# Last projection, logits and rows by channel tile, another opening, numerators' own terms added by accumulating transfers, and another order of four engines

### What does this kernel compute?

```python
def _bi_wkv(r, k, v, w, u, time_emb):
    tf = sigmoid(sum(time_emb, axis=-1))[:, None, None]
    decay = exp(-exp(w))[None, :] * (0.5 + 0.5 * tf[:, :, 0])
    ek = exp(minimum(k, 30.0)); ekv = ek * v
    # nf, df: forward scans of ekv, ek with a = a * decay + x; nb, db: backward
    euk = exp(minimum(u + k, 30.0))
    num = nf + nb - ekv + euk * v
    den = df + db - ek + euk
    return sigmoid(r) * (num / maximum(den, 1e-08)) * (0.8 + 0.2 * tf)

inp = silu(x @ W_in + b_in)
decay = sigmoid(x @ W_decay + b_decay + decay_bias)
gate = sigmoid(x @ W_gate + b_gate)
state = decay * state + (1 - decay) * inp            # scan over the tokens
x2 = x + (gate * states) @ W_out + b_out
probs = softmax(second_wkv(x2) @ Wg); the two best experts of each token, 640 slots each
```

### What does the change do?

Own terms of the numerators: two GpSimd additions for each unit become one accumulating transfer from one on-chip buffer to another. Opening: the first input is loaded first and in two halves, the small vectors are loaded from ScalarE's queue, the sigmoid of the time embedding becomes Exp and a reciprocal, the last own bias moves to ScalarE, x is copied later, and the first three gate tiles of the first sequence begin with half of their input. Last sequence: the output projection goes by output tile; residual, sigmoid, second output, logits and row transposes follow it by channel tile, with the logits in another PSUM bank. The lists of calls of PE, ACT, DVE and POOL are in another order. Cut to its core (the reordered middle of the lists is left out for PE and ACT):

```diff
-    x2_bank = lambda b, i: ps_to[:] if b < B - 1 or i % 2 == 0 else ps_f[:]
-    r2_bank = lambda b, i: ps_to[:] if b < B - 1 else ps_x[:] if i == 3 else ps_mm[:, i, :]
+    x2_bank = lambda b, i: ps_to[:] if b < B - 1 else ps_mm[:, 1 + i % 2, :]
+    r2_bank = lambda b, i: ps_to[:] if b < B - 1 else (ps_to[:], ps_f[:], ps_mm[:, 0, :], ps_x[:])[i]
...
-        sp.dma_start(vec_cond[:], cond.rearrange("b d -> (b d)").partition_broadcast(P)).then_inc(s_vec, 16)
-        for n, vector in ((W1C, w1c), (W2C, w2c), (U1C, u1c), (U2C, u2c), (BIN, b_in), (BGATE, b_gate),
-                          (BOUT, b_out), (BDEC, b_decay), (DBIAS, decay_bias)):
-            sp.dma_start(vec_rows[n * CT:(n + 1) * CT, :], vector.rearrange("(t p) -> t p", p=P)).then_inc(s_vec, 16)
-        load_f(0)
+
+        for h in range(2):
+            half = slice(h * C // 2, (h + 1) * C // 2)
+            sp.dma_start(f_rows[:, :, half], fside[0].rearrange("(i p) c -> p i c", p=P)[:, :, half]).then_inc(s_f_in if h else s_f_half, 16)
         load_x(0)
         sp.wait_ge(s_f_tp, CT)
         load_f(1)
-        load_w(0)
-        load_w(1)
-        load_w(2)
+        for n in range(4):
+            load_w(n)
+        sp.dma_start(wg[:], Wg.rearrange("(t p) e -> p t e", p=P)).then_inc(s_w, 16)
         sp.wait_ge(s_x_tp, CT)
         load_x(1)
-        load_w(3)
-        sp.dma_start(wg[:], Wg.rearrange("(t p) e -> p t e", p=P)).then_inc(s_w, 16)
         sp.wait_ge(s_template, 2)
         clear_slots(1, NE // 2)
         sp.wait_ge(s_f_tp, 2 * CT)
...
-            for i in range(2):
-                last = g.tensor_tensor(sums[r][:, i, 0], sums[r][:, i, 0], eukv[:, r, i], ALU.add)
-            last.then_inc(s_own, 1)
+            pool.dma_start(sums[r][:, :, 0], eukv[:, r], accum_op=ALU.add).then_inc(s_own, 16)
 
         def newton(u):
             r = u % 2
             pool.wait_ge(s_rec, u + 1)
             for i in range(2):
                 g.tensor_tensor(sums[r][:, i, 1], sums[r][:, i, 1], euk[:, r, i], ALU.mult)
-            pool.wait_ge(s_own, u + 1)
+            pool.wait_ge(s_own, 16 * (u + 1))
...
-        ek_products(0, 1)
         products(0)
         products(1)
+        ek_products(0, 1)
         own_add(0)
+        ek_products(1, 0)
         newton(0)
-        ek_products(1, 0)
         own_add(1)
         ek_products(1, 1)
+        products(2)
         newton(1)
-        products(2)
         own_add(2)
...
+        def gate_begin(k):
+
+            if k == 0:
+                pe.wait_ge(s_r1_half, 1)
+            m, e = GATE_TILES[k]
+            for dt in range(2):
+                nc.tensor.matmul(ps_mm[:, k % 3, :], wm[:, m, dt, e * P:(e + 1) * P], ratio_of(0, 0)[:, dt],
+                                 start=(dt == 0), stop=False)
+
...
-            for dt in range(CT):
+            for dt in range(2 if b == 0 and k < 3 else 0, CT):
...
+        def project_tile(e):
+            b = B - 1
+            for dt in range(CT):
+                if e == 0:
+                    pe.wait_ge(s_y, CT * b + dt + 1)
+                    pe.wait_ge(s_gates, CT * B)
+                last = nc.tensor.matmul(bank(e), wm[:, 3, dt, e * P:(e + 1) * P], z_gate[:, dt, :],
+                                        start=(dt == 0), stop=(dt == CT - 1))
+            last.then_inc(s_wo, 1)
+
+        def logits_tile(ct):
+            if ct == 0:
+                pe.wait_ge(s_num, 2 * len(UNITS))
+            pe.wait_ge(s_r2, B + ct)
+            if ct == 0:
+
+                nc.tensor.matmul(last_logit.rearrange("p i e -> p (i e)"), ident[:], zeros[:], start=True, stop=False)
+            for i in range(TT):
+                last = nc.tensor.matmul(last_logit[:, i, :], sig[:, ct, i * P:(i + 1) * P], wg[:, ct, :],
+                                        start=False, stop=(ct == CT - 1 and i == TT - 1))
+            if ct == CT - 1:
+                last.then_inc(s_logit, 1)
+
+        def r2_tile(ct):
+            if ct == 0:
+                pe.wait_ge(s_x2, CT * (B - 1) + 2)
+                pe.wait_ge(s_ev_x2, TT * (B - 1))
+                pe.wait_ge(s_ev_r2, TT * (B - 1))
+                pe.wait_ge(s_k, CT * B)
+            pe.wait_ge(s_r2, B + ct)
+            for i in range(TT):
+                last = nc.tensor.transpose(r2_bank(B - 1, i)[:, ct * P:(ct + 1) * P], sig[:, ct, i * P:(i + 1) * P], ident[:])
+            last.then_inc(s_to_r2, 1)
+
         def logits(b):
 
             pe.wait_ge(s_r2, b + 1)
...
+            if b >= 1:
+                pe.wait_ge(s_dest, b)
...
         pe.wait_ge(s_w, 16 * 5)
+        gate_begin(0)
+        gate_begin(1)
+        transpose_x(1, 3)
+        gate_begin(2)
         gate(0, 0)
         gate(0, 1)
...
-        project(3)
+        project_tile(1)
         places(2)
+        project_tile(2)
+        project_tile(3)
+        r2_tile(0)
+        logits_tile(0)
         x2_row(3, 0)
+        logits_tile(1)
+        logits_tile(2)
+        logits_tile(3)
+        r2_tile(1)
+        r2_tile(2)
+        r2_tile(3)
         x2_row(3, 1)
         x2_row(3, 2)
+        places(3)
         x2_row(3, 3)
-        logits(3)
-        r2_row(3, 0)
-        r2_row(3, 1)
-        r2_row(3, 2)
-        r2_row(3, 3)
-        places(3)
         pe.wait_ge(s_dest, B)
...
             act.wait_ge(s_x2, CT * (b + 1))
-            act.wait_ge(s_r1, min(b + 2, B))
-            if b == B - 1:
-                act.wait_ge(s_to_r2, TT * b)
-                act.wait_ge(s_logit, b)
+            act.wait_ge(s_r1, b + 2)
             a.activation(sig[:], xT[:, b % 2], ACT.Sigmoid).then_inc(s_sig2, 1)
+
+        def sigmoid_tile(ct):
+            act.wait_ge(s_x2, CT * (B - 1) + ct + 1)
+            if ct == 0:
+                act.wait_ge(s_r1, B)
+                act.wait_ge(s_to_r2, TT * (B - 1))
+                act.wait_ge(s_logit, B - 1)
+            a.activation(sig[:, ct], xT[:, (B - 1) % 2, ct], ACT.Sigmoid).then_inc(s_sig2, 1)
 
...
-            act.wait_ge(s_to_r2, TT * b + i + 1)
+            act.wait_ge(s_to_r2, TT * b + (i + 1 if b < B - 1 else TT))
...
-        act.wait_ge(s_setup_v, 1)
+        act.dma_start(vec_cond[:], cond.rearrange("b d -> (b d)").partition_broadcast(P)).then_inc(s_vec, 16)
+        for n, vector in ((W1C, w1c), (W2C, w2c), (U1C, u1c), (U2C, u2c), (BIN, b_in), (BGATE, b_gate),
+                          (BOUT, b_out), (BDEC, b_decay), (DBIAS, decay_bias)):
+            act.dma_start(vec_rows[n * CT:(n + 1) * CT, :], vector.rearrange("(t p) -> t p", p=P)).then_inc(s_vec, 16)
+        act.wait_ge(s_setup_v, 3)
         setup = Steps(act, s_setup_a, 0)
         setup.do(a.activation(ew[:], vec[:, W1C:W2C + 1, :], ACT.Exp))
         setup.do(a.activation(ew[:], ew[:], ACT.Exp, scale=-1.0))
-        act.wait_ge(s_setup_v, 5)
-        setup.do(a.activation(tf[:], tf[:], ACT.Sigmoid))
-        act.preload_act_table_set("natural_log_exp_and_others")
-        copy_x(0, 0)
+        act.wait_ge(s_setup_v, 6)
+        setup.do(a.activation(tf[:], tf[:], ACT.Exp, scale=-1.0))
         f_tile(0, 0)
-        copy_x(0, 1)
         f_tile(0, 1)
         ek_exp(0, 0)
         f_tile(0, 2)
-        copy_x(0, 2)
-        f_tile(0, 3)
-        copy_x(0, 3)
-        ek_exp(0, 1)
         act.wait_ge(s_setup_v, SETUP_MD2)
         setup.do(a.activation(own_bias[:, 0:B * 2 * CT], one_md2[:], ACT.Ln))
+        a.activation(own_bias[:], own_bias[:], ACT.Identity, scale=-1.0, bias=cap_k[:]).then_inc(s_consts, 1)
         act.wait_ge(s_consts, 2)
         own(0)
+        f_tile(0, 3)
+        own(1)
         first_sums(0)
-        own(1)
+        ek_exp(0, 1)
+        f_tile(1, 0)
+        copy_x(0, 0)
+        f_tile(1, 1)
...
-        sigmoid_x2(3)
+        sigmoid_tile(0)
+        sigmoid_tile(1)
+        sigmoid_tile(2)
+        sigmoid_tile(3)
         exponentials()
         x2_row(3, 0)
+        r2_row(3, 0)
+        r2_row(3, 1)
+        probabilities(3)
+        r2_row(3, 2)
+        r2_row(3, 3)
         x2_row(3, 1)
         x2_row(3, 2)
         x2_row(3, 3)
-        r2_row(3, 0)
-        r2_row(3, 1)
-        r2_row(3, 2)
-        r2_row(3, 3)
-        probabilities(3)
 
         act.wait_ge(load_sems[0], 32)
...
-        setup.mark(v.tensor_reduce(tf[:], vec_cond.rearrange("p (b d) -> p b d", b=B), AX.X, ALU.add))
+        setup.do(v.tensor_reduce(tf[:], vec_cond.rearrange("p (b d) -> p b d", b=B), AX.X, ALU.add))
+
+        setup.mark(v.tensor_scalar(tf[:], tf[:], -80.0, None, ALU.max))
         setup.mark(v.tensor_tensor(bdec[:], vec[:, BDEC], vec[:, DBIAS], ALU.add))
         dve.wait_ge(s_setup_a, 3)
+
+        setup.do(v.tensor_scalar(tf[:], tf[:], 1.0, None, ALU.add))
+        setup.do(v.reciprocal(tf[:], tf[:]))
...
-        dve.wait_ge(s_setup_a, 4)
-        v.tensor_scalar(own_bias[:], own_bias[:], -1.0, CAPV, ALU.mult, ALU.add).then_inc(s_consts, 1)
-
...
+        def first_half():
+            dve.wait_ge(s_sig1, 1)
+            dve.wait_ge(s_ratio, unit_no(0, 0, 0) + 1)
```

(270 more changed lines are left out.)

125 lines of the change are left out of this document (62 added, 63 removed).

### What does the profiler show before the change?

How to read it: one execution, slowest core, us unless ns; L and a number is a source line. 1 busy time by engine, 2 the same in 40 slices (tenths; PEclk the granted TensorE clock), 3 DMA queues, 4 the chain that set the end, 5 groups by cost and what they waited for, 6 DMA issues and landing times.

```text
span 1174.6 us, 16917 instructions
## 1 busy us (share of the span) xinstructions
PE 1037.9 (88%) x5022; PEld 819.8 (70%) x5023; DVE 679.7 (58%) x942; ACT 528.4 (45%) x842; POOL 320.7 (27%) x248
## 2 busy tenths in 40 slices
PE   2239997896998399999999999999999999999994
PEld 1114444444455389988999899889898888999893
DVE  2899999899997333343334333455555344333553
ACT  5756576656553223333333333444544334333543
POOL 2688573764676400003000200020303002000302
PEclk8559998997987599999999999999999999999997
DMA  4980110020222432226123522363644425111721
GB/s 162 330 249 0 36 52 20 37 108 1 73 108 85 161 129 88 78 80 152 71 71 113 120 71 71 119 147 110 211 143 136 143 71 151 71 71 74 222 71 21
DMA packets 62878, 124.25 MB, mean 106 GB/s; under 512 B 4710, under 2 KB 4746, under 8 KB 62856
## 3 DMA queue, kind: packets, MB, share of 16 engines
q1 hardware_dynamic: 54200, 106.86, 26.2%
q0 software_dynamic: 8656, 17.13, 7.2%
HBM read 91.99 MB, written 35.22 MB: 108 GB/s over the span
## 4 chain that ended last, share of the span: by engine, by line
PE 60%; issue 2%; ACT 1%; DVEq 1%; DVE 1%; POOL 0%; ACTq 0%; POOLq 0%
PE ps_y L1445 10%; PE ps_y L1446 10%; PE ps_y L1447 10%; PE ps_h L1425 10%; PE ps_h L1426 9%; PE ps_h L1427 9%; PE ps_t L1395 1%; POOL out_dram L1374 0%; ACT xh L1540 0%; ACT y L1547 0%; DVEq L1485 0%; DVE hl L1602 0%; ACT w1h L1512 0%; DVE w1l L1563 0%; ACTq L1485 0%
## 5 line engine op out<-in xcount | busy, mean ns | idle before, releaser
L1425 PE MATMUL ps_h<-xh,w1h 128*128 128x320 f32 (+3 forms) x768 | 247.1, 322 | 7.8 <-issue 3.6
L1374 POOL DMA_INDIRECT out_dram<-y,token x40 | 64.7, 1618 | 655.8 <-ACT y L1547 489.0
L1427 PE MATMUL ps_h<-xh,w1l 128*128 128x320 f32 (+3 forms) x768 | 243.3, 317 | 0.0
L1426 PE MATMUL ps_h<-xl,w1h 128*128 128x320 f32 (+3 forms) x768 | 243.2, 317 | 0.0
L1602 DVE SCALAR_TENSOR_TENSOR hl<-ps_h,hh 128x320 fp32r<-128x320 f32 (+1 forms) x192 | 106.9, 558 | 193.0 <-ACT hh L1536 188.4
L1445 PE MATMUL ps_y<-w2h,hh 128*128 128x512 f32 x528 | 206.5, 391 | 1.8 <-DVE hl L1602 1.8
L1446 PE MATMUL ps_y<-w2h,hl 128*128 128x512 f32 x528 | 206.7, 391 | 0.0
L1447 PE MATMUL ps_y<-w2l,hh 128*128 128x512 f32 x528 | 206.2, 390 | 0.0
L1566 DVE TENSOR_TENSOR w2l<-raw,w2h 128x512 fp32r<-128x512 f32 x128 | 88.5, 692 | 196.8 <-ACT w2h L1515 196.8
L1536 ACT ACTIVATE hh<-ps_h 128x320 fp32r<-128x320 f32 (+1 forms) x192 | 94.2, 491 | 231.5 <-PE ps_h L1427 231.4
L473 PE MATMUL ps_mm<-ratios,wm 128*128 128x512 f32 x384 | 169.6, 598 | 18.6 <-DVE ratios L1081 15.9
(11 more groups left out here) (179 smaller groups left out, 1215.1 us busy)
## 6 DMA issues: line engine op xcount, KB each, us to landing
raw<-in_L_ffn_w_dram SPq DMA_DIRECT2D x64, 1024.0 KB, 7.2
slots<-r_rows SPq DMA_DIRECT2D x8, 1302.5 KB, 16.8
rows<-slots SPq DMA_DIRECT2D x8, 1302.5 KB, 8.0
f_rows<-in_fside_BxSxS_dram SPq DMA_DIRECT2D x4, 1024.0 KB, 5.6
rows<-in_x_dram SPq DMA_DIRECT2D x4, 1024.0 KB, 6.6
out_dram<-rows SPq DMA_DIRECT2D x4, 1024.0 KB, 4.3
slots<-r_rows POOLq DMA_DIRECT2D x1, 1302.5 KB, 12.7
rows<-slots SPq DMA_DIRECT2D x5, 260.5 KB, 3.6
```

What stands on the lines that cost most here:

```text
L1425: nc.tensor.matmul(o, w1h[:, j, dt, :], xh[:, dt, lo:hi], start=(dt == 0), stop=False)
L1426: nc.tensor.matmul(o, w1h[:, j, dt, :], xl[:, dt, lo:hi], start=False, stop=False)
L1427: last = nc.tensor.matmul(o, w1l[:, j, dt, :], xh[:, dt, lo:hi], start=False, stop=(dt == CT - 1))
```

### How fast was the old version?

| | before |
|---|---|
| time, median of 3 | 1176.67 us (1176.59 to 1178.94) |
| profiled execution, time / span | 1176.28 / 1174.6 us |
| busy over the span: PE, DVE, ACT, POOL | 1037.9, 679.7, 528.4, 320.7 us |
| DVE busy in 80 to 120, 120 to 160, 160 to 200 us | 38.66, 39.79, 39.42 us of 40 |
| DVE busy in 240 to 280, 320 to 340, 340 to 360 us | 39.79 of 40, 19.85 and 19.83 of 20 us |
| PE busy in 80 to 120, 200 to 240, 240 to 280 us | 40.00, 37.06, 30.49 us of 40 |
| DMA share in 40 to 80 us | 1.06 (320 GB/s) |
| clear of slots on GpSimd's queue, 1302.5 KB | 12.7 us to landing |
| expert phase begins | about 412 us |

### What happened to the run time?

Change in run time: -1.7%.

The changed kernel took 1158.27 us (1157.81 to 1160.73) against 1176.99 us (medians of four); the ratio is 0.9834 with a 95% interval of 0.9816 to 0.9851, so it is faster by 18.7 us. The forecast was 1150 us.

The account below looks back on a forecast made before the run. The prediction took VectorE to bound the kernel up to about 375 us, the expert phase behind it untouched; gains of 10.5 + 4.7 + 13 + 5 less 7 make 26, so 1150 us from 1176.7, range 1132 to 1167.

Parts of the forecast that it names:

- The opening: Before VectorE's first scan: scan at 14 us instead of 24.49, gaining 10.5, plus 4.65 us from a wait that goes.
- 7 us had been taken off: Deduction of 7 us for 512 KB transfers competing with slot clears from 40 to 80 us and a nearly full matmul engine.
- VectorE's queue bounds the kernel up to about 375 us: VectorE's windows from 80 to 360 us are filled almost without a gap; time moves by what its queue gains.
- the wait of before: VectorE's wait of 4.65 us at 47.41 us, taken as one for the copies of x and expected to go.
- The 13 us: Gain credited to VectorE's clamps and other operations without GpSimd's own-term additions; clamps alone lose about 19 us in both buffers.
- The tiled end: Logit matmuls behind the last product: by channel tile 1.75 us of 6.99 stays behind it, a gain of 5 us.
- The rival: Own-term transfers land late, each of 16 units hands on about 3 us, costing 48, about 1198 us; chance of slower 0.07.

### Why was the prediction right in direction and too large by 8 us?

The main cause: the kernel is faster by 18.7 us because the accumulating transfers take GpSimd's additions off VectorE's back and because the last sequence goes by channel tiles. With the additions put back alone the changed kernel took 1171.9 us (0.9936 of the kernel before, against 0.9834), and its last projection ended 14.0 us later. With the last sequence put back alone it took 1168.6 us (0.9901), and 45.7 instead of 35.1 us passed from the last projection's end to the first expert matmul. Against these stand 5.4 us by which the new opening and orders, without the transfers, end the last projection later than before: -14.0 - 10.2 + 5.4 = -18.8.

That the time still came within 8 us of the forecast is partly luck, as errors of both signs met. The opening was to gain 15.2 us and lost 0.8, and the reordered lists cost 4 to 5 us that had no term. Against that the end gave 5.2 us more than forecast, and 7 us had been taken off for transfers beside the clears and a full TensorE, while in the changed kernel no engine was seen to wait for such a transfer.

Point by point:

- That VectorE's queue bounds the kernel up to about 375 us was right for the changed lists with additions: there VectorE was busy for 271.4 of 277.7 us between 79.25 us and the last projection. It was not the whole limit in the lists of before: with the transfers alone in the kernel before, VectorE had 18.3 us less to do and the time stayed (0.9992, 0.9981 to 1.0003); with transfers only from the fifth unit on it was 0.9957. Relief of 14 us by the trace came out only in the changed lists. These are slower by themselves: from the first gates to the last projection they took 278.0 us with additions against 273.8 in the kernel before, and 263.1 with transfers. The forecast had no term for that loss. How much each single reordering adds or costs was not measured.
- The step that failed is the opening, which was to gain 10.5 us at the first scan and 4.65 us by a wait that goes. The first scan came at 18.91 us, not 14, a gain of 5.6, and by the time that the first gates' input was complete the changed kernel was 0.8 us late (79.19 against 78.42). VectorE stood for 16.44 us in one piece: the change puts a transpose of the third sequence ahead of three transposes of the second sequence's x in TensorE's list, and its load sat in SyncE's queue behind three clears of 1302.5 KB; it was issued at 46.24 us and used at 66.89, 20.7 us later, where the loads of this input have a median of 6.7 us to landing. With this load issued ahead of the clears, nothing else changed, the kernel took 1142.7 us (0.9690, 0.9673 to 0.9707), and of 15.4 us gained at the gates' input 14.0 arrived at the experts. So an opening of the size forecast (15 us) was there to be had, and one wait took it. The forecast had read the wait of before as one for the copies of x. It had followed neither that wait to its load (TensorE stood 14.37 us for the second sequence's x) nor the new list of TensorE to the load that its next entry needs.
- The Trainium skill, page "DMA: Bandwidth & Descriptors", section "Queues, rings and completion order", says that on each DMA engine the descriptors of an issuing engine's row are consumed in ring order. The trace agrees: the same load took 20.7 us to its use behind three clears and 8.3 us (issued 42.99, used 51.32) ahead of them.
- The 13 us that clamps and other operations were to win back from GpSimd's additions were near: undoing the transfers cost 12 us by the ratios (0.9936 against 0.9834), 14.0 by the trace, and about 15 us (0.9815 against 0.9690) when the load was moved as well. VectorE's busy time moved more than the kernel did: 669.0 us with additions, 643.5 with transfers, 25.5 less. About half of that did not reach the time: from the first gates at 79.25 us to the last projection VectorE was busy for 20.0 us less (271.4 against 251.5), but it was idle for 5.3 us more.
- The Trainium skill, page "SBUF — State Buffer", section "SBUF: two separate sides", says that a GpSimd instruction and a VectorE operation in a two-port mode, or with two inputs in SBUF, take one shared pair of ports as an exclusive lock, held for a whole instruction, so that the other blocks. This case's numbers agree with a block of that kind: the mean of a clamp was 1315 ns (odd buffer) with the additions and 728 with the transfers, and a pair of clamps with GpSimd idle took 0.88 us. That these clamps take the shared pair was not shown by itself.
- The tiled end was to give 5 us and gave 10.2. The forecast counted only the logits behind the last product (VectorE's wait for them fell from 7.08 to 1.79 us). The other half comes from the step before: from the last projection's end to the last product's end 8.0 us passed before and 2.8 after, since the placing of the third sequence's rows (2.5 us on VectorE before), the last two ratios (2.4 us) and the first tile's product now run while the projection goes on. The new order has a cost ahead of the projection: TensorE stood 6.14 us for ScalarE's copy of a row of the third sequence until 3.4 us before the projection, and ScalarE had stood 11.62 us for the transfers that dispatch the rows of the sequence before. What that wait costs the kernel was not tried.
- For transfers that compete with the clears, and for a TensorE nearly full, 7 us were taken off. Transfers can cost something in the opening: in the kernel before, transfers for all units delayed the first gate matmul by 4.2 us, and with the first four units left out by 0.7. But the delay was not a wait for a late transfer: nearly all of it was one product of VectorE that took 6.92 us instead of 3.15, for a reason that stays open. One transfer was late, landing some 10 us after its issue, and cost GpSimd 4.22 us. In the changed kernel the load behind the clears, and no transfer, made the long wait.
- The rival, in which each unit hands on 3 us of a late transfer, did not come: the transfers landed after 5.1 and 5.4 us in the median, GpSimd's Newton steps did not wait for one in the changed kernel's first 412 us, and VectorE waited 1.4 us in all for a ratio's input.

### What carries over to other kernels?

When an order of instructions changes, follow the new list of each in-order engine to the load that each entry needs, and that load to its place in its queue: one entry moved ahead of its data made VectorE stand 16 us here, and one load moved ahead of the clears took 14 to 17 us off the kernel. Relief of a contended engine need not reach the time; the same transfers were worth 0 to 5 us in one order and 12 to 15 in another. At the end of a chain, count each step that tiling overlaps, not only the last.

### What did the runs show of the hardware?

- An accumulating transfer of 512 KB within on-chip memory costs GpSimd 1.24 us to issue and lands after 5.1 to 5.4 us in the median. In the kernel before, with transfers, one that was issued at 74.36 us, beside the clears of slots, released the engine that waited for it only 10.4 us later.
- Small loads came later here beside large ones: with 2 MB of inputs issued in 0.82 to 2.53 us, the last 2 KB vector, issued at 4.64 us, let TensorE start at 9.60 us; before, issued at 4.02 us ahead of the large loads, at 5.52. No run tried the order by itself.
- A clamp of 128x512 elements took 0.44 us with GpSimd idle; the mean of 16 was 0.73 and 0.87 us (the two buffers) with transfers and 1.25 and 1.32 us with GpSimd's additions. One VectorE product of 128x2048 elements took 6.92 us, where its median in the same kernel was 2.35; the reason stays open.
